# Time mix with transposes behind the output product and sums ahead of the mixes; first norms of two stages moved into the stage in front

## What was changed

In the time mix, TensorE does the output product before it turns the next slab; VectorE does the eight sums `z` ahead of the next slab's mixes; ScalarE and GpSimd finish the last two quotients before the next slab's evictions and differences. The first slab of the feed-forward and the first slab of channel mix G are loaded and normalized in the stage in front (`following`, `early`). Half of the feed-forward's key weight is loaded at the time mix's end, into the room of two of its weights; the key weight's layout in SBUF is now by quarters for that. In the feed-forward, the value weight's load waits for the first transposes, and so does the prefetch in both channel mixes; the first load of activations is issued ahead of the rows `zload(0)`.

```diff
@@ -159,7 +159,7 @@
         for i in range(4):
-            a.activation(self.ybf_t[:, i, :], self.xt[:, i, :], AF.Identity, bias=self.nb[:, i:i + 1],
+            a.activation(self.ybf_t[i], self.xt[:, i, :], AF.Identity, bias=self.nb[:, i:i + 1],
                          scale=self.ve[:, i:i + 1]).then_inc(self.S.e_y.up(), 1)
@@ -264,6 +264,9 @@
                 load(p + 2)
+            if p == NS - 1:
+                e.wait_ge(S.ybf.h, S.ybf.b + 4 * NS)
+                following.load(e)
             for r in range(4 * p - 4, 4 * p):
@@ -359,16 +362,18 @@
                 wkv(q, dt)
-            for cb in range(8):
-                if q + 1 < NS:
+            for g in range(8):
+                if q > 0:
+                    z(q - 1, g)
+            if q + 1 < NS:
+                for cb in range(8):
                     mix_k(q + 1, cb)
-                if q > 0:
-                    z(q - 1, cb)
-            if q + 1 < NS:
                 for cb in range(8):
...
                 stats(q + 2)
+            if q + 2 == NS:
+                following.stats(v)
             if q + 1 < NS:
@@ -454,10 +459,10 @@
                     y(q * 4 - 7 + dt)
+            recip(q * 8 + 6)
+            recip(q * 8 + 7)
             if q + 1 < NS:
                 turned(q + 1)
-            recip(q * 8 + 6)
-            recip(q * 8 + 7)
             S.tables.use(a, "sigmoid_and_others")
@@ -467,6 +472,9 @@
                 norm(q + 2)
+            if q + 2 == NS:
+                a.wait_ge(S.tp.h, S.tp.b + 8 * NS)
+                following.norm(a, M.eps)
         for r in range(NR - 4, NR):
@@ -500,10 +508,10 @@
                     product(i - 2)
+            product(q * 8 + 6)
+            product(q * 8 + 7)
             if q + 1 < NS:
                 differences(q + 1)
-            product(q * 8 + 6)
-            product(q * 8 + 7)
             for dt in range(8):
@@ -511,6 +519,9 @@
                 g.tensor_mul(M.mT[:, dt, :], M.mp[:, dt, :], M.sr[:, i % 4, :]).then_inc(S.mt.up(), 1)
+        g.wait_ge(S.k_ps.h, S.k_ps.b + 8 * NS)
+        g.wait_ge(S.v_ps.h, S.v_ps.b + 8 * NS)
+        prefetch(g)
@@ -567,12 +578,12 @@
                 ins.then_inc(S.v_ps.up(), 1)
-            if q + 1 < NS:
-                turn(q + 1)
             if q > 0:
...
                 t.wait_ge(S.p_ld2.h, S.p_ld2.n)
+            if q + 1 < NS:
+                turn(q + 1)
             for dt in range(8):
@@ -622,26 +633,42 @@
         self.zc = at("zc", 151552, [128, 2, 4, 1024], F32)
+
+        self.ny01 = at("ny01", 147456, [128, 2, 1024], BF16)
+        self.ny2 = at("ny2", 204832, [128, 1024], BF16)
+        self.ny3 = at("ny3", 207616, [128, 1024], BF16)
+        self.est = at("est", 209664, [128, 48], F32)
+        self.eag = at("eag", 209856, [128, 8], F32)
+        self.enm = at("enm", 209888, [128, 4], F32)
+        self.eve = at("eve", 209920, [128, 4], F32)
+        self.enb = at("enb", 209952, [128, 4], F32)
         self.xr = at("xr", 184352, [128, 2, 1024], F32)
...
+def load_key(g, S, M, fk_d, c):
+
+    sig = (S.p_ld7, S.p_ld8, S.p_ld9, S.p_ld10)[c]
+    for a in range(8):
+        g.dma_start(out=M.fk[:, c, a, :], in_=fk_d[a * 128:a * 128 + 128, c * 1024:c * 1024 + 1024]).then_inc(sig.up(16), 16)
+
+
 def load_ffn(g, S, M, fk_d, fr_d, fv_d):
-    for c, sig in enumerate((S.p_ld7, S.p_ld8, S.p_ld9, S.p_ld10)):
-        for a in range(8):
-            g.dma_start(out=M.fk[:, a, c * 1024:c * 1024 + 1024],
-                        in_=fk_d[a * 128:a * 128 + 128, c * 1024:c * 1024 + 1024]).then_inc(sig.up(16), 16)
+    load_key(g, S, M, fk_d, 2)
+    load_key(g, S, M, fk_d, 3)
     for a in range(8):
         g.dma_start(out=M.fr[:, a, :], in_=fr_d[a * 128:a * 128 + 128, :]).then_inc(S.p_ld11.up(16), 16)
+    g.wait_ge(S.tp.h, S.tp.b + 8)
     for a in range(28):
...
-def stage_ffn(nc, block, S, ident, M, x_in, z_in, x_out, act_d, srf_d, fk_d, fr_d, fv_d, prm_d, next_wv, next_rest):
+def stage_ffn(nc, block, S, ident, M, x_in, z_in, x_out, act_d, srf_d, fk_d, fr_d, fv_d, prm_d, next_wv, next_rest, early, following):
     stand = S.new_stage()
+    early.counted()
     mem = contextlib.ExitStack()
@@ -677,7 +704,6 @@
-        load(0)
         for j, p in enumerate(prm_d):
@@ -731,8 +757,8 @@
+        acts(0)
         zload(0)
-        acts(0)
         gates(0)
@@ -751,6 +777,9 @@
                 zload(u + 2)
+            if u + 2 == NS:
+                e.wait_ge(ost[0].h, ost[0].n)
+                following.load(e)
         e.wait_ge(ost[0].h, ost[0].n)
@@ -776,7 +805,6 @@
-        norm_in(0)
         v.wait_ge(S.prm.h, S.prm.b + 64)
@@ -815,6 +843,8 @@
                 v.wait_ge(S.v_ev.h, S.v_ev.n)
+                if u == NS - 1 and g == 4:
+                    following.stats(v)
                 zz = M.zc[:, pr, mt, nh * 512:nh * 512 + 512]
@@ -850,9 +880,6 @@
-        ve, nb = root(0)
-        for i in range(4):
-            norm_in(0, i, ve, nb)
         a.wait_ge(S.prm.h, S.prm.b + 64)
@@ -879,6 +906,8 @@
         for u in range(NS):
+            if u == NS - 1:
+                following.norm(a, M.eps)
             ve, nb = root(NS + u)
@@ -915,7 +944,8 @@
                         t.wait_ge(S.ybf.h, S.ybf.b + q * 4 + i + 1)
-                    ins = t.transpose(pT[cb % 2][:, i, :], M.ybf[:, i, cb * 128:cb * 128 + 128], ident[:])
+                    yb = early.ybf_t[i] if q == 0 else M.ybf[:, i, :]
+                    ins = t.transpose(pT[cb % 2][:, i, :], yb[:, cb * 128:cb * 128 + 128], ident[:])
                 ins.then_inc(S.tp.up(), 1)
@@ -1109,6 +1139,7 @@
         v.wait_ge(S.prm.h, S.prm.b + 32)
+        v.wait_ge(S.tp.h, S.tp.b + 8)
         for cb in range(8):
@@ -1839,17 +1872,23 @@
-        stage_wkv(nc, block, S, ident, MixerMem(nc), x_in, z_scr, wk, wv, wr, wo, p1p)
+        A = MixerMem(nc)
         F = FfnMem(nc)
...
         M = AttnMem(nc)
+        EF = Early(S, rows(z_scr)[0:4], A.xt, [A.ybf[:, i, :] for i in range(4)], A.st[:, 0], A.ag[:, 0], A.nm[:, 0],
+                   A.vs[:, 0], A.ns[:, 0])
+        EG = Early(S, rows(x1)[0:4], F.zc[:, 0], [F.ny01[:, 0, :], F.ny01[:, 1, :], F.ny2[:], F.ny3[:]], F.est[:],
+                   F.eag[:], F.enm[:], F.eve[:], F.enb[:])
+        stage_wkv(nc, block, S, ident, A, x_in, z_scr, wk, wv, wr, wo, p1p, EF,
+                  lambda g: (load_key(g, S, F, fwk, 0), load_key(g, S, F, fwk, 1)))
         stage_ffn(nc, block, S, ident, F, x_in, z_scr, x1, actT, srf, fwk, frc, fwv, p2p,
                   lambda g: load_one(g, G.w[2], g_w[2], S.p_ld6),
-                  lambda g: (load_one(g, G.w[0], g_w[0], S.p_ld4), load_one(g, G.w[1], g_w[1], S.p_ld5)))
+                  lambda g: (load_one(g, G.w[0], g_w[0], S.p_ld4), load_one(g, G.w[1], g_w[1], S.p_ld5)), EF, EG)
         L = [early_qkv(S, s, M, x2) for s in range(2)]
-        E = Early(S, rows(x3)[0:4], H.xt, H.ybf, H.st[:, 0], H.ag[:, 0], H.nm[:, 0], H.ve[:, 0], H.nb[:, 0])
-        stage_cmix(nc, block, S, ident, "G", G, x1, x2, g_w, g_mu, lambda g: load_wqkv(g, S, M, wqkv), None, L[0])
+        E = Early(S, rows(x3)[0:4], H.xt, [H.ybf[:, i, :] for i in range(4)], H.st[:, 0], H.ag[:, 0], H.nm[:, 0], H.ve[:, 0], H.nb[:, 0])
+        stage_cmix(nc, block, S, ident, "G", G, x1, x2, g_w, g_mu, lambda g: load_wqkv(g, S, M, wqkv), EG, L[0])
         for s in range(2):
...
             stage_attn(nc, block, S, ident, s, M, x2, x3, wout,
```

More of the change, by code:

```diff
@@ L223, in __init__, with stage_wkv @@
         self.eps = at("eps", [128, 2], F32)
-def stage_wkv(nc, block, S, ident, M, x_in, z_out, wk_d, wv_d, wr_d, wo_d, prm_d):
+def stage_wkv(nc, block, S, ident, M, x_in, z_out, wk_d, wv_d, wr_d, wo_d, prm_d, following, prefetch):
     stand = S.new_stage()
@@ L601, in at @@
             return nc.alloc_sbuf_tensor_at("F" + name, shape, dt, offset=MEM0 + off)
-        self.fk = at("fk", 0, [128, 8, 4096], BF16)
+        self.fk = at("fk", 0, [128, 4, 8, 1024], BF16)
         self.fr = at("fr", 65536, [128, 8, 1024], BF16)
@@ L931, in tensor @@
                         t.wait_ge(S.mix.h, S.mix.b + q * 16 + ct + 1)
-                    ins = t.matmul(pK[n % 4][:], M.fk[:, ct, ft * 128:ft * 128 + 128], M.mixk[:, ct, :],
+                    ins = t.matmul(pK[n % 4][:], M.fk[:, ft // 8, ct, ft % 8 * 128:ft % 8 * 128 + 128], M.mixk[:, ct, :],
                                    start=(ct == 0), stop=(ct == 7))
@@ L1233, in turn @@
                         t.wait_ge(S.ybf.h, S.ybf.b + q * 4 + i + 1)
-                    ins = t.transpose(pT[cb % 2][:, i, :], M.ybf[:, i, cb * 128:cb * 128 + 128], ident[:])
+                    yb = early.ybf_t[i] if q == 0 and early else M.ybf[:, i, :]
+                    ins = t.transpose(pT[cb % 2][:, i, :], yb[:, cb * 128:cb * 128 + 128], ident[:])
                 ins.then_inc(S.tp.up(), 1)
@@ L1343, in early_qkv @@
     x_rows = x_in.rearrange("(s i g) d -> s g i d", s=2, g=4)
-    return Early(S, [x_rows[s, 0, i * 128:i * 128 + 128, :] for i in range(4)], M.first[s], M.ybf, M.est[:], M.eag[:],
```

(1 more changed line is left out.)

## The program it belongs to

```python
# layer 0, first block; n = layernorm(x)
xn = layer_norm(n, ln1_w, ln1_b); lx = time_shift(xn)
k = (xn * mk + lx * (1 - mk)) @ w_key      # mv with w_value: v, mr with w_recept: r
out = wkv(exp(time_decay), time_first, k, v)   # two running sums along time, and a quotient
z = n + (out * sigmoid(r)) @ w_output
xn2 = layer_norm(z, ln2_w, ln2_b); lx2 = time_shift(xn2)
fk = (xn2 * fmk + lx2 * (1 - fmk)) @ f_w_key   # 1024 -> 4096
fr = (xn2 * fmr + lx2 * (1 - fmr)) @ f_w_recept
a = z + sigmoid(fr) * (square(relu(fk)) @ f_w_value)
x1 = x + layernorm(a)
# layer 0, second block (channel mix): xr, xk are shifted mixes of layernorm(x1)
x2 = x1 + layernorm(sigmoid(xr @ W_r) * (square(relu(xk @ W_k)) @ W_v))
```

## Baseline

| of the profiled execution, slowest core | value |
|---|---|
| its own time | 4798.19 us |
| its span | 4796.6 us |
| TensorE matmul busy | 3909.3 us, 82% |
| VectorE, ScalarE, GpSimd busy | 2402.2, 2370.1, 830.3 us |
| granted TensorE clock, mean of the core | 0.897 |
| time mix, last load or store to its end | about 9 to 732 us |
| feed-forward, first and second half | about 733 to 1393, and to 1895 us |
| the third slab's last VectorE scan-step instruction begins (L336) | 284.64 us, 1.23 us long |
| two evictions of turned blocks on ScalarE (L419) | 1.45 us, next two 1.61 us later |
| statistics of one slab on VectorE | 310.72 to 316.8 us |
| first exponential of the fourth slab (L449) | 324.74 us |

### One profiled run, no edit

The page is one execution under the profiler, slowest core; times in us unless marked ns, Lnnn a source line. Parts: engine busy times, 40 slices in busy tenths (PEclk is TensorE's granted clock), DMA queues, the critical chain, the costliest instruction groups (busy, mean ns, idle before and its releaser), DMA issues.

```text
span 4796.6 us, 63883 instructions; the slowest of 8 cores (4781.5 to 4796.6 us)
## 1 busy us (share of the span) xinstructions
PE 3909.3 (82%) x19202; PEld 1667.4 (35%) x19456; DVE 2402.2 (50%) x3917; ACT 2370.1 (49%) x3378; POOL 830.3 (17%) x638
## 2 busy tenths in 40 slices
PE   3778776999969996588879699985878999748886
PEld 1333332444434442233334333332433333223333
DVE  5999974656522332566534324444423444446653
ACT  3454543454520000344432599973328999534442
POOL 3656452000000223011110001111000111201111
PEclk9898897999989998688889699997988999878888
DMA  6122129522254666322230300016121000352222
GB/s 141 53 71 88 53 71 198 136 102 93 85 160 167 211 212 166 101 107 106 90 108 1 89 1 1 1 45 162 58 58 32 1 1 1 95 152 88 107 90 85
DMA packets 144442, 430.08 MB, mean 90 GB/s; under 512 B 18160, under 2 KB 18160, under 8 KB 144112
## 3 DMA queue, kind: packets, MB, share of 16 engines
q1 hardware_dynamic: 113008, 369.34, 22.4%
q0 software_dynamic: 31104, 56.64, 7.6%
HBM read 339.80 MB, written 125.83 MB: 97 GB/s over the span
## 4 chain that ended last, share of the span: by engine, by line
PE 60%; DVE 14%; issue 10%; ACT 7%; DMA 5%; SPq 2%; POOL 1%; DVEq 0%; ACTq 0%; POOLq 0%
PE FpK L932 9%; PE FpK L964 9%; PE L1DpoR L1726 4%; PE L0DpoR L1726 4%; PE L1Dpsc L1691 4%; PE L0Dpsc L1691 4%; PE L0pQ L1463 2%; PE L1pQ L1463 2%; PE FpR L947 2%; PE GpG L1257 2%; PE HpG L1257 2%; PE L1DpoD L1726 1%; DVE Amixv L290 1%; PE GpG L1280 1%; PE L0DpoD L1726 1%
## 5 line engine op out<-in xcount | busy, mean ns | idle before, releaser
L1631 ACT ACTIVATE Lptb<-L1Dpsc 128x1024 bf16<-128x1024 f32 x544 | 506.4, 1075 | 70.5 <-PE L1Dpsc L1684 56.5
L1631 ACT ACTIVATE Lptb<-L0Dpsc 128x1024 bf16<-128x1024 f32 x544 | 506.4, 1075 | 69.6 <-PE L0Dpsc L1684 55.4
L964 PE MATMUL FpK<-Ffv,Factc 128*128 128x512 bf16 x2007 | 442.0, 380 | 40.7 <-DMA Factc<-actT 38.6
L932 PE MATMUL FpK<-Fmixk,Ffk 128*128 128x512 bf16 x2001 | 454.7, 387 | 5.6 <-DVE Fmixk L776 1.8
L1669 POOL TENSOR_TENSOR Losum<-Losum,Lodg 128x1024 bf16<-128x1024 bf16 x64 | 126.5, 1976 | 1091.5 <-DVE Lodg L1576 1091.3
L791 DVE TENSOR_TENSOR Factb<-Frelu 128x512 bf16<-128x512 f32 x256 | 174.8, 689 | 248.8 <-ACT Frelu L864 248.8
L964 PEld LDWEIGHTS FpK<-Ffv,Factc 128*128 128x128 bf16 x2048 | 200.8, 98 | 281.9 <-issue 41.7
L932 PEld LDWEIGHTS FpK<-Fmixk,Ffk 128*128 128x128 bf16 x2048 | 204.0, 100 | 253.7 <-issue 22.3
L864 ACT ACTIVATE Frelu<-FpK 128x512 f32<-128x512 f32 x256 | 152.2, 598 | 259.2 <-PE FpK L932 204.7
L1726 PE MATMUL L1DpoR<-Lptb,Lvres 128*65 128x512 bf16 x768 | 238.3, 392 | 0.3 <-ACT Lptb L1631 0.3
L1726 PE MATMUL L0DpoR<-Lptb,Lvres 128*65 128x512 bf16 x768 | 238.3, 392 | 0.3 <-ACT Lptb L1631 0.3
(11 more groups left out here) (269 smaller groups left out, 7019.8 us busy)
## 6 DMA issues: line engine op xcount, KB each, us to landing
actT<-Factb SPq DMA_DIRECT2D x64, 512.0 KB, 2.6
Factc<-actT SPq DMA_DIRECT2D x8, 4096.0 KB, 17.2
Axt<-x_in SPq DMA_DIRECT2D x32, 512.0 KB, 6.5
Axr<-x_in SPq DMA_DIRECT2D x32, 512.0 KB, 4.6
z_scr<-Axr SPq DMA_DIRECT2D x32, 512.0 KB, 3.3
Fxt<-z_scr SPq DMA_DIRECT2D x32, 512.0 KB, 9.0
Fzc<-z_scr SPq DMA_DIRECT2D x32, 512.0 KB, 6.0
Fxr<-x_in SPq DMA_DIRECT2D x32, 512.0 KB, 10.0
```

What stands on the lines that cost most here:

```text
L932: ins = t.matmul(pK[n % 4][:], M.fk[:, ct, ft * 128:ft * 128 + 128], M.mixk[:, ct, :], start=(ct == 0), stop=(ct == 7))
L964: ins = t.matmul(pK[n % 4][:], M.actc[:, pr, ft // 4, at:at + 128], M.fv[:, ft, nh * 512:nh * 512 + 512], start=(ft == 0), stop=(ft == 31))
L1631: a.activation(M.ptb[:, n % 3].rearrange("p a q -> p (a q)"), psc[n % 2][:].rearrange("p a q -> p (a q)"), AF.Exp).then_inc(S.pt.up(), 1)
```

## A guess before measuring

The time mix slab was taken as bound by VectorE's scans, then one serial passage. 48 us lost there, minus 26, 9 and 37 gained at the borders, gave −24 us, so 4783 us; range 4757 to 4811.

## On the chip

Slower: a run takes 0.63% more time than it did.

The changed kernel is slower: 4836 us against 4804 us (medians of ten and eight runs), a ratio of 1.0063 with a 95% interval from 1.0047 to 1.0080.

A forecast was written before the change was run, and what follows sets the result against it.

The forecast's parts named there:

- The passage becomes serial, with product, transposes and differences in this order: Time mix slab: scans, sums, output product, transposes, evictions, differences in turn; transposing starts near 297, differences run about 298.5 to 309 us.
- 7.5 us lost in each of five slabs: Time mix: the second mix starts near 309.5 us instead of 301.8, about 7.5 us lost per slab in five slabs.
- About 11 us for the slab that also makes the early statistics and norm: Time mix, sixth slab: it also gets the feed-forward's first statistics and norm, now on the path; about 11 us lost.
- 26 us at the feed-forward's entry: Feed-forward's start: transposes wait for little more than parameters, half the key weight is loaded; full matmul stream near 752, not 777.7.
- 9 us at the load of activations: Feed-forward: the activations' load takes 31.3 us behind two megabytes of other rows; issued in front of them, 9 us less.
- 37 us at channel mix G: Channel mix: one load left of two in series, no weight prefetch against it; product near 1934 instead of 1971 us.
- The strongest way to a slower kernel: Slabs delayed 14 us or more by GpSimd slowing mixes; late parameters and prefetches halve the borders' gain; about 4835 us.

## Afterwards

### Why the prediction was wrong

I forecast 4783 us: 48 us lost in the time mix, 72 us gained at three places, the entry of the feed-forward, the load of activations for its second half and the entry of channel mix G. The kernel took 4836 us, outside my range of 4757 to 4811, because the loss was larger and the gain smaller: in the traces, as a mean of the eight cores, 84 us were lost and 45 gained.

The main cause of the measured outcome is the new order of the work inside a slab of the time mix. With the whole old order put back on all engines, and the rest of the change kept, the kernel took 4765.3 us; with it, 4836.2 us. So the order costs 71 us, and everything else together gains about 36 to 41 us against the kernel before (one run of it beside that kernel took 4801.2 us, ten others had a median of 4806.7). The order sets output product, transposes, evictions, differences and mixes one behind another after the last scan; in the kernel before, transposes and evictions ran under the last scans, and the product ran beside differences and mixes. Each of two parts costs by itself: with the sums ahead of the mixes alone the time rose from 4765.3 to 4802.9 us, since VectorE takes no mix until the eighth group of the product is there; with the quotients ahead of the evictions alone it rose to 4811.1 us, since the evictions then wait for the last scan. With both it was 4857.2 us (one run), more than the two together. The traces say so more closely, by the start of the time mix's last sum: the sums alone put it off by 32.8 us, the quotients alone by 46.2, both by about 90, the whole order by 72.6. Turning behind the product thus takes 17 us back (21 by the times), as the product then goes on 0.75 us behind the last scan and not 6.9; but it can't be had without the sums in front, and these two alone are at 4842.5 us.

Point by point:

- **The passage becomes serial, with product, transposes and differences in this order: right.** The product's third group was forecast for the scans' end and came 0.75 us after it. Differences were to start 12.6 us after that end, and did at 14.7. What I had not seen is that this passage is not the only way to lose the time: with the transposes in their old place, the sums in front cost 33 us and the quotients in front 46, each by itself.
- **7.5 us lost in each of five slabs: this step failed, in size.** A slab grew by 12.2 to 14.4 us. Counted from the scans' end in the third slab, the second mix was to start at 23.6 us and did at 27.5, and it took 11.66 us instead of the 8.97 that I kept without a word. About 2.1 us of the miss are the product: I took 10.7 us from a row in which TensorE had stood idle for only 2.3 us before, and it took 12.74. In the first 4.7 us of it the granted clock was 0.51 of full speed, after 11.3 us of idleness that the new order makes. The other part is VectorE: eight mixes take 5.4 us while GpSimd is idle, 9.0 while GpSimd multiplies with gaps, 11.6 while it works without gaps. In the serial order all of GpSimd's differences and products stand beside the first two sets of mixes, and without gaps. Nothing was changed to test this part alone; it is read from the traces.
- **About 11 us for the slab that also makes the early statistics and norm: right in its part for the norm.** With the old order that slab is 11.3 us longer than before on core 1 (87.9 against 76.6), and the time mix 11.5 longer as a mean of the cores. I had let this 11 stand for the whole sixth slab; it grew by about 17 (93.9 us on core 0).
- **26 us at the feed-forward's entry: this step failed, in its mechanism.** I counted only loads that go away. A stage begins when the last transfer of the one before has landed, and the prefetch of half the key weight is such a transfer: it is issued after GpSimd's last product of the stage, and 27.7 us of the chain are its landing. From the last sum to the entry it is 23.8 us instead of 3.8 on core 1; from the entry to gapless matmuls 19.9 instead of 45.4. The net gain is 5.5 us (5.3 as a mean of the cores). With the prefetch issued ahead of the last products the entry came 11.2 us after the last sum instead of 25.1 (mean of the cores), but the gapless matmuls came 4.9 us later after the entry, and the kernel took 4830.1 us, 6 us less than with the change.
- **9 us at the load of activations: nearly right.** TensorE's idle time in front of the second half fell from 37.6 to 30.5 us and the stretch from the first half's gapless matmuls to there shrank by 7.4, as means of the eight cores. Core 1 shows less, 36.3 to 31.5 us and 2.3.
- **37 us at channel mix G: nearly right.** From entry to gapless matmuls it saved 39.0 us on core 1 (39.3 as a mean). But the feed-forward's end grew by 9.5 us (6.8 as a mean): VectorE's early statistics stand in the middle of the last slab's gates (the feed-forward's closing product with the sigmoid), and waited there 17.8 us for their rows. So 32.5 us of the 37 were left as a mean of the cores.

```profile
1944.68 0.69 DVE L105 BATCH_NORM_STATS2 Fest<-Fzc 128x6 f32<-128x512 f32 x1 [17.83 <-DMA Fzc<-x]
...
1950.85 0.68 DVE L843 TENSOR_TENSOR Fgate<-Fsrfc,FpK 128x512 f32<-128x512 bf16 x1
```

TensorE's last matmul of the half starts at 1946.3, but the gate of the sixth group of eight is taken only at 1950.85, with two more behind it. No run took this wait away alone; that it makes the 9.5 us is read from the trace and not shown by a run.

The strongest way to a slower kernel that I named came close in its numbers: 14 us a slab, mixes slowed by GpSimd, prefetches that halve the borders' gain (45 of 72 us were left), 4835 us. It did not name the slow clock in the product, nor what sums and quotients cost by their place alone. I gave slower by over 0.5% a chance of 0.08, though that GpSimd slows the mixes could be read before the change: mixes at 0.67 us each with GpSimd idle and 1.12 with it at work were both in the slab before.

### What to carry to other kernels

Each engine takes its work in order, so an edit that puts one group ahead of another makes the second wait for all that the first waits for. Before moving a consumer ahead, ask whether its producer is ready at that place; if it comes in pieces, as the eight groups of a product do, work that is ready should stay between them. And when a step moves, carry its duration from a row with the same neighbours (same clock, same other engine at work), not from where it stood. A prefetch put at the end of a stage is part of that stage's end: look for its landing, not for its issue. And one core can mislead: the stretch before the second half of the feed-forward shrank by 2.3 us on core 1 and by 7.4 as a mean of the eight.

### What the runs showed of the hardware

- **VectorE and GpSimd slow each other on tiles in SBUF.** In the kernel after, eight of VectorE's mixes (128x512 bf16, two inputs in SBUF) took 5.39 us with GpSimd idle and 11.66 us beside GpSimd's gapless products. GpSimd's eight differences took 10.70 us beside the mixes, and 8.0 us with VectorE not mixing, in the kernels with the sums in front and the transposes in their old place. The Trainium skill, page "SBUF — State Buffer", section "Who interferes with whom", says that a VectorE instruction with two SBUF inputs contends with a GpSimd instruction that reads SBUF. The trace agrees: the mixes have two inputs in SBUF, and the differences read it. The Trainium skill calls this contention an exclusive lock in the same section. The trace bears that out less closely: if each instruction held it for its whole length, a mix (0.67) and a difference (1.0) one after the other would take 1.67 us a pair, and the pairs took 1.34 to 1.45. In the kernel before, core 0, VectorE mixes for 9.00 us beside 5.95 us of GpSimd's work (stretch and its length, busy us and count of PE, PEld, DVE, ACT and POOL, granted clock, DMA share, GB/s):

```profile
301.80:310.80 9.00, 9.00 (x43) 4.12 (x42) 9.00 (x10) 2.98 (x5) 5.95 (x5) 1.00 0.61 209
```

In the kernel after, core 1, it mixes for 11.60 us beside 10.47, and for 5.36 beside none:

```profile
330.80:342.40 11.60, 8.68 (x38) 3.52 (x36) 11.60 (x9) 3.61 (x5) 10.47 (x7) 1.00 0.00 0
348.00:353.40 5.40, 0.14 (x1) 0.00 (x0) 5.36 (x9) 4.59 (x14) 0.00 (x0) 0.96 0.00 0
```

- **The granted clock fell in the gap that the order made.** Stretches of the kernel after, core 1, with the same columns:

```profile
289.20:293.00 3.80, 3.62 (x17) 1.47 (x15) 3.70 (x5) 2.29 (x4) 2.46 (x2) 1.00 0.01 2
293.00:304.00 11.00, 0.00 (x0) 0.00 (x0) 10.79 (x13) 3.67 (x6) 5.82 (x5) 0.59 0.00 0
304.00:308.70 4.70, 4.61 (x12) 1.62 (x13) 1.23 (x2) 0.80 (x3) 3.01 (x3) 0.51 0.28 112
308.70:316.80 8.10, 8.10 (x41) 3.73 (x40) 2.75 (x4) 0.00 (x0) 0.00 (x0) 1.00 0.60 185
```

TensorE's first two groups run at full clock (1.00, that is 2.4 GHz), it is idle for 11 us, and the next twelve matmuls run at about half (0.51, that is 1.2 GHz). The Trainium skill, page "TensorE: Matmul & The Clock Gate", Part 1, names just these two levels, and the trace agrees. The half clock cost this product about 2 us in a slab (12.74 against 10.7 us, an estimate), a small part of the 14. In the kernel before the clock is low too, 0.50 from 280.0 to 283.4 us, behind 6.9 us of waiting, and 0.72 on to 287.0 us. But there it meets the transposes and the product's first two groups, most of them while VectorE still scans.
